# Normalisation and routing per 512 tokens, with rows scattered into expert regions, in place of routing over all tokens and gathers

**Profiler page.** One profiled execution on the slowest core, in us unless ns is written; L12 is line 12 of the kernel. 1 busy time (PEld: TensorE's weight loads), 2 busy tenths in 40 slices (PEclk: granted clock), 3 DMA queues, 4 the chain that ended last, 5 costly groups with the idle time before them and its releaser, 6 DMA issues. The chain is left out here.

```text
span 5625.7 us, 82593 instructions
## 1 busy us (share of the span) xinstructions
PE 4538.4 (81%) x24812; PEld 2586.4 (46%) x24812; DVE 2799.6 (50%) x4899; ACT 2290.5 (41%) x3727; POOL 1440.1 (26%) x1427
## 2 busy tenths in 40 slices
PE   4679999966999995878859779999998331999993
PEld 3323333422333333256636557777776200667672
DVE  4978888487888845334430234444444720111113
ACT  2536666253666643256622135444544100111110
POOL 6710000063000001022210033333332236344441
PEclk7879999987999997589969889999999565999996
DMA  6632222044222200001010000000000101333445
GB/s 89 182 95 77 76 79 64 0 142 128 77 79 79 76 8 5 1 2 45 22 31 0 0 8 1 2 1 1 1 1 1 39 11 29 99 101 101 109 98 158
DMA packets 374109, 298.06 MB, mean 53 GB/s; under 512 B 57997, under 2 KB 359488, under 8 KB 373952
## 3 DMA queue, kind: packets, MB, share of 16 engines
q1 hardware_dynamic: 342976, 251.73, 15.9%
q0 software_dynamic: 22528, 37.85, 3.4%
q10 hardware_dynamic: 8448, 6.29, 0.4%
HBM read 195.29 MB, written 99.26 MB: 52 GB/s over the span
## 5 line engine op out<-in xcount | busy, mean ns | idle before, releaser
L796 DVE TENSOR_REDUCE att_neg_max<-att_s_ps 128x1 f32<-128x512 f32 x1536 | 995.8, 686 | 196.7 <-PE att_s_ps L610 189.7
L738 ACT ACTIVATE att_probs<-att_st_ps 128x1024 f32<-128x1024 f32 x768 | 750.2, 1016 | 405.5 <-PE att_st_ps L673 405.4
L610 PE MATMUL att_s_ps<-main_H 96*128 96x512 bf16 x1536 | 556.6, 395 | 98.2 <-DVE att_neg_max L796 62.8
L673 PE MATMUL att_st_ps<-main_H 99*128 99x512 bf16 x1536 | 460.7, 382 | 12.9 <-DMA main_H<-att_max_rows 6.2
L2393 PE MATMUL slots_hid_ps<-slots_xT,slots_w 96*128 96x512 f32 x960 | 420.8, 595 | 0.0
L610 PEld LDWEIGHTS att_s_ps<-main_H 96*128 96x128 bf16 x1536 | 132.9, 97 | 610.7 <-DVE att_neg_max L796 509.3
L654 PE MATMUL att_o_ps<-att_probs,att_v_sb 128*32 128x512 f32 x3072 | 410.1, 606 | 1.4 <-ACT att_probs L738 1.4
L2157 POOL TENSOR_TENSOR sets_shifted<-sets_logits,sets_high 128x768 f32<-128x768 f32 x64 | 209.9, 3280 | 750.1 <-DVE sets_high L2213 750.1
L2430 ACT ACTIVATE slots_hid<-slots_hid_ps 128x512 f32<-128x512 f32 x240 | 143.3, 597 | 617.6 <-PE slots_hid_ps L2393 617.6
L771 POOL CAST att_max_parts<-att_neg_max 128x16 bf16<-128x16 f32 x96 | 18.8, 196 | 1215.9 <-DVE att_neg_max L796 1215.9
L2404 PE MATMUL slots_out_ps<-slots_w,slots_hid 128*128 128x192 f32 x1920 | 318.7, 326 | 1.3 <-DVE slots_y L2454 1.3
(11 more groups left out here) (312 smaller groups left out, 7952.2 us busy)
## 6 DMA issues: line engine op xcount, KB each, us to landing
slots_w<-in_L_ffn_w_dram SPq DMA_DIRECT2D x80, 576.0 KB, 5.3
main_H<-q_parts SPq DMA_DIRECT2D x576, 64.0 KB, 2.2
main_H<-k_parts SPq DMA_DIRECT2D x576, 64.0 KB, 2.2
v_rows<-proj_v_sb SPq DMA_DIRECT2D x96, 256.0 KB, 3.1
att_v_sb<-v_rows SPq DMA_DIRECT2D x96, 256.0 KB, 2.9
q_parts<-main_H SPq DMA_DIRECT2D x96, 192.0 KB, 2.3
k_parts<-main_H SPq DMA_DIRECT2D x96, 192.0 KB, 2.6
combine_y<-y_rows SPq DMA_DIRECT2D x32, 384.0 KB, 4.5
```

The costliest lines, as they stand in the source:

```text
L610: pe.matmul(s_ps[:, m % 2, :], q_sb[0:96, s, h, P * q:P * q + P], k_sb[0:96, s, h, :], start=True, stop=True).then_inc(s_done, 1)
L673: last = pe.matmul(st_ps[:, h, :], k_sb[0:ROWS, s, h, P * t:P * t + P], q_sb[0:ROWS, s, h, :], start=True, stop=True)
L738: act.activation(probs[:, t % 2, 2 * half:2 * half + 2, :], st_ps[:, 2 * half:2 * half + 2, :], ACT.Exp, scale=SCALE).then_inc(exp_done, 1)
L796: dve.tensor_reduce(neg_max[:, s % 2, h, q:q + 1], s_ps[:, m % 2, :], AX.X, ALU.max, negate=True).then_inc(s_read, 1)
```

**Old kernel.**

- median of 3 runs: 5625.52 us
- profiled execution: its own time, its span: 5627.54 us, 5625.7 us
- busy share of the span: PE, DVE, ACT, POOL: 81%, 50%, 41%, 26%
- set attention ends, experts stage begins (first load issued): 4393.50 us
- last logits copied by VectorE: 4548.38 us
- first and last indirect DMA of the list: 4576.82 and 4743.75 us
- first transposes of slot products: 4766.15 us
- slot products, 5300 to 5350 and 5450 to 5500 us: PE busy: 50.00 of 50 us each
- combination, 5550 to 5626 us: DMA share, PE busy: 0.80, 0.00
- norm, four tiles on VectorE: statistics; their aggregation; scaling; addition to H: 1.13; 0.38; 1.23; 0.96 us

**Computes.**

```python
def layernorm(x, gamma=None, beta=None):          # over the last axis, eps 1e-5
    ...
h = h + attention_over_sets(layernorm(h))
# the last line of reference():  h = h + _L1_ffn_ref(_layernorm(h), ...)
residual = layernorm(h)                           # hidden_states
tokens = layernorm(residual, gamma, beta)         # (8192, 192)
probs = softmax(tokens @ router_w)                # 8 experts
topw, topi = top_k(probs, 2); topw = topw / sum(topw)
y = silu(tokens @ w1[e]) @ w2[e]                  # 192 -> 768 -> 192, for each expert e
h = h + residual + sum over the two chosen experts of topw * y
```

**Change tried.**

`turned_norm` (for this stage) and `route` are replaced by one block, `dispatch`. It goes through the 16 groups of 512 tokens with all engines at once: VectorE takes statistics and normalises, GpSimd forms both reciprocal roots, ScalarE scales the rows twice (one copy for each choice), TensorE transposes and takes the logits, VectorE chooses the experts and forms the slot numbers from a running count, and GpSimd scatters the rows themselves, 8 indirect DMAs of 128 rows per group, into `x_slots`, where each expert has a region of fixed size. A row carries its place in `y_rows` as a further column. GpSimd's loop is written so that the roots of group g + 2 come ahead of the scatters of group g, and ScalarE's so that the exponentials of a group come ahead of the next group's scaling. Rows that fill the last group of every region, and eight groups of spare rows, are written by DMA from `fill`. In `slot_products` the gathers are replaced by contiguous loads, and the numbers for the scatter of results come from the loaded rows.

```diff
 
 SLOT_GROUPS = 2 * TOKENS // GROUP_ROWS + 8
-SLOTS = SLOT_GROUPS * GROUP_ROWS
+EXPERTS = 8
+CAP = TOKENS + GROUP_ROWS
+DUMP = EXPERTS * CAP
+WIDE = D + 4
+SPARE = 8
+FILLS = EXPERTS + SPARE
...
-    x_rows = nc.dram_tensor("x_rows", (TOKENS, D), F32).ap()
-    y_rows = nc.dram_tensor("y_rows", (2 * TOKENS + SLOTS, D), F32).ap()
-    slot_rows = nc.dram_tensor("slot_rows", (SLOTS, 1), F32).ap()
+    assert E == EXPERTS
+    x_slots = nc.dram_tensor("x_slots", (DUMP + SPARE * GROUP_ROWS, WIDE), F32).ap()
+    y_rows = nc.dram_tensor("y_rows", (Y_ROWS, D), F32).ap()
...
-            turned_norm(nc, "moe_norm", H, idn, xT, twice=True, gamma_beta=gamma_beta, store_to=x_rows)
-            route(nc, xT, router, idn, const["routing"], gates, tokens, results, group_expert, slot_rows, E)
-        slot_products(nc, idn, gamma_beta, w1, w2, hidden, tokens, results, group_expert, x_rows, y_rows)
+        group_base = st.sb("group_base", [P, SLOT_GROUPS], I32)
+        dispatch(nc, H, idn, gamma, beta, router_w, const["routing"], gamma_beta, gates, group_expert, group_base, x_slots)
+        slot_products(nc, idn, gamma_beta, w1, w2, hidden, group_expert, group_base, x_slots, y_rows)
...
+def dispatch(nc, H, idn, gamma, beta, router_w, routing, gamma_beta, gates, group_expert, group_base, x_slots):
...
+                sp.wait_ge(fill_set, 1)
+                for j in range(SPARE):
+                    first = DUMP + j * GROUP_ROWS
+                    sp.dma_start(x_slots[first:first + GROUP_ROWS, :].rearrange("(p k) w -> p k w", k=TT),
+                                 fill[:, EXPERTS + j, :, :]).then_inc(filled, 16)
+                sp.wait_ge(table_set, 1)
+                for e in range(E):
+                    count = sp.value_load(counts_i[0:1, e:e + 1], min_val=0, max_val=TOKENS)
+                    sp.dma_start(x_slots[bass.ds(count + e * CAP, GROUP_ROWS), :].rearrange("(p k) w -> p k w", k=TT),
+                                 fill[:, e, :, :]).then_inc(filled, 16)
+                sp.wait_ge(filled, 16 * FILLS)
+                for half in range(2):
+                    sp.wait_ge(scattered[half], 16 * 2 * TT * (GROUPS // 2))
...
+                pool.memset(power[:, :], -0.5).then_inc(power_set, 1)
+                pool.memset(rows[:, :, :, :, :].rearrange("p a n k w -> p (a n k w)"), 0.0).then_inc(zeroed, 1)
+                pool.memset(fill[:, :, :, :].rearrange("p f k w -> p (f k w)"), 0.0).then_inc(zeroed, 1)
+                pool.wait_ge(power_set, 1)
+                def powers(g):
+                    half = g % 2
+                    n = g * 4
+                    pool.wait_ge(var_done, g + 1)
+                    if g >= 2:
+                        pool.wait_ge(rows_done, (g - 1) * 2 * TT)
+                    pool.tensor_tensor(rstd[:, half, :], var[:, half, :], power[:, :], ALU.pow).then_inc(rstd_done, 1)
+                    pool.wait_ge(rstd_done, g + 1)
+                    pool.tensor_tensor(square[:, :], mean_var[:, half, :, 1], rstd[:, half, :], ALU.mult).then_inc(pool_steps, 1)
+                    pool.wait_ge(pool_steps, n + 1)
+                    pool.tensor_tensor(square[:, :], square[:, :], rstd[:, half, :], ALU.mult).then_inc(pool_steps, 1)
+                    pool.wait_ge(pool_steps, n + 2)
+                    pool.tensor_scalar(square[:, :], square[:, :], EPS, None, ALU.add).then_inc(pool_steps, 1)
+                    pool.wait_ge(pool_steps, n + 3)
+                    pool.tensor_tensor(rstd2[:, half, :], square[:, :], power[:, :], ALU.pow).then_inc(pool_steps, 1)
+                    pool.wait_ge(pool_steps, n + 4)
+                def scatter(g):
+                    half = g % 2
+                    pool.wait_ge(slots_ready, g + 1)
+                    pool.wait_ge(rows_done, (g + 1) * 2 * TT)
+                    pool.wait_ge(numbered, (g + 1) * 2)
+                    for n in range(2):
+                        for k in range(TT):
+                            pool.indirect_dma_start(x_slots[:, :], bass.IndirectOffsetOnAxis(ap=slots[:, half, n, k:k + 1].bitcast(U32), axis=0),
+                                                    rows[:, half, n, k, :], None).then_inc(scattered[half], 16)
+                powers(0)
+                powers(1)
+                for g in range(GROUPS):
+                    if g + 2 < GROUPS:
+                        powers(g + 2)
+                    scatter(g)
...
+                def turn(g):
+                    half = g % 2
+                    pe.wait_ge(rows_done, g * 2 * TT + TT)
+                    if g >= 2:
+                        pe.wait_ge(turned_copied, (g - 1) * 2)
+                    for c in range(2):
+                        for k in range(TT):
+                            last = pe.transpose(turned[:, half, c, P * k:P * k + P], rows[:, half, 0, k, C2 * c:C2 * c + C2], idn[:, :])
+                    last.then_inc(turned_done, 1)
+                def score(g):
+                    half = g % 2
+                    pe.wait_ge(turned_copied, g * 2 + 2)
+                    if g >= 2:
+                        pe.wait_ge(exp_ready, g - 1)
+                    for k in range(TT):
+                        for c in range(2):
+                            last = pe.matmul(logits[:, half, E * k:E * k + E], xT[:, half, c, P * k:P * k + P], router[:, c, :],
+                                             start=(c == 0), stop=(c == 1))
+                    last.then_inc(logits_done, 1)
+                def rank(g):
+                    half = g % 2
+                    pe.wait_ge(masks_ready, g + 1)
+                    if g >= 1:
+                        pe.wait_ge(slots_ready, g)
+                    pe.matmul(ranks[:, 0:TT * E], before, both[:, half, :, :].rearrange("p t e -> p (t e)"), start=True, stop=False)
+                    pe.matmul(ranks[:, 0:TT * E], ones, seen[:, half, 0:TT, :].rearrange("p t e -> p (t e)"), start=False, stop=True).then_inc(ranked, 1)
+                turn(0)
+                score(0)
+                for g in range(GROUPS):
+                    if g + 1 < GROUPS:
+                        turn(g + 1)
+                        score(g + 1)
+                    rank(g)
...
+                def scale_rows(g):
+                    half = g % 2
+                    act.wait_ge(once_done, (g + 1) * TT)
+                    act.wait_ge(pool_steps, (g + 1) * 4)
+                    if g >= 2:
+                        act.wait_ge(scattered[half], 16 * 2 * TT * (g // 2))
+                        act.wait_ge(turned_done, g - 1)
+                    for n in range(2):
+                        for k in range(TT):
+                            act.activation(rows[:, half, n, k, 0:D], once[:, half, k, :], ACT.Copy, scale=rstd2[:, half, k:k + 1]).then_inc(rows_done, 1)
+                def copy_turned(g):
+                    half = g % 2
+                    act.wait_ge(turned_done, g + 1)
+                    if g >= 2:
+                        act.wait_ge(logits_done, g - 1)
+                    for c in range(2):
+                        act.activation(xT[:, half, c, :], turned[:, half, c, :], ACT.Identity, bias=gamma_beta[:, c, 1:2],
+                                       scale=gamma_beta[:, c, 0:1]).then_inc(turned_copied, 1)
+                def exponentials(g):
+                    act.wait_ge(exp_ready, g + 1)
+                    act.activation(exps[:, :, :], left[:, :, :], ACT.Exp).then_inc(exp_done, 1)
+                scale_rows(0)
+                copy_turned(0)
+                for g in range(GROUPS):
+                    exponentials(g)
+                    if g + 1 < GROUPS:
+                        scale_rows(g + 1)
+                        copy_turned(g + 1)
...
+                def statistics(g):
+                    half = g % 2
+                    if g >= 2:
+                        dve.wait_ge(pool_steps, (g - 1) * 4)
+                    for k in range(TT):
+                        dve.bn_stats(stats[:, half, k, :], H[:, g * TT + k, :]).then_inc(normed, 1)
+                    dve.wait_ge(normed, g * 2 * TT + TT)
+                    for k in range(TT):
+                        dve.bn_aggr(mean_var[:, half, k, :], stats[:, half, k, :]).then_inc(normed, 1)
+                    dve.wait_ge(normed, g * 2 * TT + 2 * TT)
+                    dve.tensor_scalar(var[:, half, :], mean_var[:, half, :, 1], EPS, None, ALU.add).then_inc(var_done, 1)
+                def normalise(g):
+                    half = g % 2
+                    dve.wait_ge(rstd_done, g + 1)
+                    if g >= 2:
+                        dve.wait_ge(rows_done, (g - 1) * 2 * TT)
+                    for k in range(TT):
+                        dve.tensor_scalar(once[:, half, k, :], H[:, g * TT + k, :], mean_var[:, half, k, 0:1], rstd[:, half, k:k + 1],
+                                          ALU.subtract, ALU.mult).then_inc(once_done, 1)
+                    dve.wait_ge(once_done, (g + 1) * TT)
```

(263 more changed lines are left out.)

219 lines of the change are left out of this document (10 added, 209 removed).

**Estimate beforehand.** A cycle over two groups through the row buffer's halves was taken to bound the preparation: 256 us, plus 27 ahead and 20 and 10 behind, 313 instead of 373, so 5565 us, 8 in 10 between 5535 and 5602.

**Outcome.** The kernel needs nearly the same time, 0.5% more.

The changed kernel takes 5654.52 us (median of 5 runs, 5649.58 to 5658.19), against 5626.24 us for the kernel before (5 runs). The ratio is 1.005, 95% interval 1.0035 to 1.0065: 28 us slower. The two profiled executions differ by 22.1 us of span: the preparation is 28.6 us longer, while the part ahead of it is 3.3 us shorter and the part behind it 3.2.

The account below looks back on a forecast made before the run.

Parts of the forecast that it names:

- a cycle over two groups through the two halves of the row buffer: In the preparation: scatters, landing, scaling, transposes, copy, scores and VectorE's work recur every two groups, 31 to 33 us.
- VectorE's 11.5: VectorE's work per group in the preparation: 4.4 us for statistics, scaling and addition, plus about 34 small steps at 0.2.
- Sixteen groups: The preparation's loop over all groups: 16 us a group, 16 x 16 = 256 us.
- Until the first group's logits: Start of the preparation: GpSimd clears 12,544 + 3,136 columns, 13.3 us, then the first group's hop; 27 us in all.
- GpSimd's work for a group: In the preparation: eight scatters, 10.5 us, two powers at 1.04 and three small steps, some 13.5 us.
- From the first scatter until scaling begins: In each group: 10.5 us for scatters and about 2.3 more until the last has landed.
- The scores: TensorE's scores in the forecast cycle, after transposes and copy: about 2.5 us.
- The end: After the groups: last scatters and eight fills, 20 us, then a barrier with a contiguous load of x, 10.
- The other side: In the preparation: whole-row scatters or unrolled code hold each group at 21 us, giving 5645 us; slower had chance 0.06.

**Why the prediction was wrong.**

The prediction was 5565 us; measured were 5654.52 us, 28 us slower than before instead of 60 us faster. It looked for the change in the right part of the kernel: the slot products and the combination took 859.6 us before and 856.3 us after, and the preparation ahead of them (normalisation, routing, lists or scatters) went from 372.7 to 401.3 us.

**The main cause.** In TensorE's program, the transposes and the scores of the next group, `turn(g + 1)` and `score(g + 1)`, stand ahead of the matmuls that rank this group's choices, `rank(g)`. The transposes of group g + 1 read rows that ScalarE can write only when the scatters of group g - 1 have left the same half of the two-part buffer. So the ranks of g, whose input was ready at 4580.8 us, ran at 4593.69, 12.9 us later, and only they let VectorE form the slot numbers that the next scatters need. The cycle from one group's scatters to the next group's is 23.75 us: 12.1 from the first scatter until the last has landed and scaling begins, 1.5 scaling until the first transpose, 2.0 transposes, 1.5 copies, 3.4 scores until the ranks begin, 1.1 ranks, 1.3 slot numbers and 0.8 to the next scatter. Two changes show it. With `rank(g)` moved ahead of `turn(g + 1)`, nothing else changed, the kernel took 5556.72 us and 16.5 us a group; with the order kept and a third part in the row buffer it took 5525.57 us and 14.07 us a group. With both it took 5558.08 us, so the third part does nothing once the ranks stand first. The kernel before took 5630.79 us in the runs beside these three.

**The step that failed** is "a cycle over two groups through the two halves of the row buffer", 31 to 33 us for two groups, so 16 a group. The prediction named the parts of that cycle and sized them well, but closed it over two groups, as if group g could go on to its own scatters while group g + 1 waits for its buffer. TensorE's order joins the two. The prediction's terms sum to 31.4 us with VectorE's 11.5; what recurs every group is 12.1 us of scatters and landing and 11.65 us behind them, since VectorE's work but for the slot numbers lies beside the scatters and not behind them. Sixteen groups took 353.8 us where 256 were forecast: 98 us more, and the measured time is 90 us over the forecast.

That the kernel with the ranks first took 5556.72 us and 16.5 us a group, so near to 5565 and 16, does not bear the forecast cycle out; it is a coincidence. A third part of the buffer would spread the forecast cycle over three groups and so shorten the period if that cycle bound, and it changed nothing there (5558.08 us). What binds in that kernel is another cycle over one group, which the prediction did not have: VectorE's choice, the ranks, and behind them in TensorE's program the transposes and scores of the next group.

The Trainium skill, "TensorE: Matmul & The Clock Gate", section "Step-by-step: what each phase is for", says that TensorE may pull weight loads ahead but that matmuls stay in program order. The trace agrees: the rank matmuls, with their masks ready for 12.9 us, began only with the end of the scores (4590.26 and 3.58 us; 4593.69).

**The terms that held.** Until the first group's logits 27 us were forecast, 25.4 measured, most of it the clearing of 3,136 and 12,544 columns (2.71 and 10.56 us; 13.3 forecast). GpSimd's work for a group was put at 13.5 us, and it is 13.7. VectorE's was put at 11.5 us (4.4 of it for statistics, scaling and addition, for which the table of before gives 1.13 + 0.38 + 1.23 + 0.96 = 3.70); with the ranks first it took 8.5 us from a group's logits to its masks (4578.28 to 4586.80), 0.8 for gates and row numbers while the ranks run, and 1.3 for slot numbers. From the first scatter until scaling begins 12.8 us were forecast, 12.1 measured. The scores were taken at 2.5 us and took 3.58 for 16 matmuls with a weight load each. The end was put at 30 us and took 22.1, for the fills (issued from 4772.03 on for 10.4 us) ran beside the last scatters (to 4782.5).

**The other side.** The prediction gave one way to a slower kernel, 21 us a group and 5645 us, and blamed scatters of whole rows or unrolled code. The size was near (23.75 us and 5654.52 us), and by luck: the reasons were not those. Whole rows landed in 2.5 us (median), sooner than the 4.7 us of the list's single values before, scatters were issued 1.38 us apart where it was 1.31 before, and with three parts of the buffer the same unrolled code ran at 14.07 us a group.

**Where the expected gain went.** Nothing of it was given back elsewhere. The scatters of before lay alone in 167 us; after, they lie beside other work, but that work waits in turn: in a turn of 23.75 us GpSimd is idle for 10.1, TensorE for over 15 and ScalarE's scaling for 12.4. What the scatters overlap with is VectorE's part for the most; the next group's way through ScalarE and TensorE lies behind them, where the next scatters have to wait for it.

**What to carry to other kernels.**

Before a period is summed from engine times and buffers, walk each in-order queue once round its loop and write down, for every entry, what the entry ahead of it waits for. Software pipelining that puts the next item's first step ahead of this item's last step on one engine lends this item the next one's waits; with a two-part buffer that can turn a cycle over two items into one over one. In the trace it shows as an instruction without idle time of its own that starts long after its input (here 12.9 us), behind one with a long wait; the cure is either another order or one more part of the buffer. They are not worth the same, and they don't add. Here the buffer's part gave 129 us and the order 98, for the new order makes the next item's first step wait for this item's last one; with both, the time was that of the new order alone.

**What the runs showed of the hardware.**

While GpSimd cleared 12,544 columns, a small instruction of VectorE stood still. Timeline of the changed kernel (start, length, engine, line, operation, idle time before):

```profile
4392.86 10.56 POOL L2357 MEMSET disp_fill<- 128x12544 f32 x1
4393.04 1.14 DVE L2492 BATCH_NORM_STATS2 disp_stats<-main_H 128x6 f32<-128x192 f32 x4 [3.15 <-DMA disp_known<-in_routing_dram]
...
4394.62 8.81 DVE L2497 TENSOR_SCALAR disp_var<-disp_mean_var 128x4 f32<-128x4 f32 x1
...
4403.98 0.17 DVE L2497 TENSOR_SCALAR disp_var<-disp_mean_var 128x4 f32<-128x4 f32 x1
```

The statistics ran at their usual pace (1.14 us for four tiles) beside the memset, but the tensor_scalar on 128 x 4 took 8.81 us and ended at 4403.43, with the memset (4403.42); the same instruction took 0.17 us right after. In the three kernels of the experiments it took 8.87, 10.12 and 10.06 us at this place, each time to the end of the same memset. The Trainium skill, "SBUF — State Buffer", section "Who interferes with whom", says that VectorE's tensor_scalar can run in a mode that uses the ports it shares with GpSimd, and that whoever comes second is then fully blocked; the trace agrees. Here it cost little, since GpSimd's first root stood behind the same memset. VectorE's first rows came only after it. What the stage would gain without the memset was not tried.

The other surprise is the landing time: an indirect DMA of 128 rows of 784 bytes landed 2.5 us after its issue (median), one of 128 values of 4 bytes after 4.7 us in the kernel before. Why was not tested.
